# Two gather loops whose steps take two units of 128 edges, each with a block of its own, and 32 blocks read one pass earlier

### What is the reference?

```python
h = relu(layernorm(x))                                  # layer 0
agg = segment_sum(h[src], dst, N)
deg = segment_sum(ones, dst, N)
z = relu(agg / max(deg, 1) @ W_l.T + b_l + h @ W_r.T)
x1 = x + batchnorm(z) * gamma0 + beta0
h1 = relu(layernorm(x1))                                # layer 1, 8 heads of 64
Q, K, V = h1 @ Wq, h1 @ Wk, h1 @ Wv
s = exp(clip(sum_d(K[src] * Q[dst]) / 8, -5, 5))        # edges x heads
attn = segment_sum(V[src] * s, dst, N) / (segment_sum(s, dst, N) + 1e-6)
result = x1 + batchnorm(h1 + attn) * gamma1 + beta1
```

### What does the change do?

A table entry (an item) now stands for 128 edges and its own block. A step holds two items, which may have two different blocks; each engine loads an item's fields (new, PSUM half, column) from one table and branches once per item. In `attend`, TensorE also waits for the flush of the block whose PSUM half it reopens. `attended` reads blocks 0 to 31 of `x1` into `x1_kept`; `finish` reads the other 17.

```diff
-    GE = G * P
-    GROUPS = -(-E // GE)
-    ITERS = -(-(GROUPS + WINDOWS - 1) // U)
+    GROUPS = -(-E // P)
+    ITERS = -(-(GROUPS + WINDOWS - 1) // (U * G))
     STEPS = ITERS * U
-    TCH = -(-(STEPS + U) // P)
+    TCH = -(-(STEPS * G) // P)
     TS = TCH * P
+    NEW, PAR, COL, FIELDS = 0, 1, 2, 3
+    KEPT_FOURS = 8
+    KEPT = KEPT_FOURS * NB
...
         def flush_before(s):                                  # aggregate, VectorE
-            [new] = load_values(mybir.EngineType.DVE, new_t, s, 1, 1)
-            with dve.If(new):
+            news = load_fields(mybir.EngineType.DVE, G * s - 1, NEW, FIELDS * (G - 1) + 1)
+            for g in range(G):
+                with dve.If(news[g * FIELDS]):
...
                 s = i * U + u                                 # aggregate, TensorE
-                [par] = load_values(mybir.EngineType.PE, par_t, s, 1, D)
-                [new] = load_values(mybir.EngineType.PE, new_t, s, 1, 1)
-                with pe.If(new):
...
+                fields = load_fields(mybir.EngineType.PE, G * s, NEW, FIELDS * G)
                 for g in range(G):
+                    new, par, at = fields[g * FIELDS:(g + 1) * FIELDS]
+                    with pe.If(new):
+                        w = pe.value_load(win_t[0:1, ds(G * s + g, 1)], min_val=0, max_val=WINDOWS - 1)
+                        open_window(w, at, par)
+                    if g == 0:
+                        pe.wait_ge(hot_made, s + 1)
+                        pe.wait_ge(rows_in[u], (i + 1) * 16 * G)
...
         def flush_ended(s, i, u):                             # attend, VectorE
-                [new] = load_values(mybir.EngineType.DVE, new_t, s, 1, 1)
-                with dve.If(new):
...
+                fields = load_fields(mybir.EngineType.DVE, G * s - 2, PAR, FIELDS * G)
+                for g in range(G):
+                    par, at, new = fields[g * FIELDS:(g + 1) * FIELDS]
+                    with dve.If(new):
+                        dve.wait_ge(ps_made, s + U)
+                        alone(dve)
+                        flush(at, par)
...
         def total(s, i, u):                                   # attend, TensorE
-            [par] = load_values(mybir.EngineType.PE, par_t, s, 1, D)
-            [new] = load_values(mybir.EngineType.PE, new_t, s, 1, 1)
-            pe.wait_ge(clipped, s + 1)
-            with pe.If(new):
...
+            fields = load_fields(mybir.EngineType.PE, G * s, NEW, FIELDS * G)
             for g in range(G):
+                new, par, _ = fields[g * FIELDS:(g + 1) * FIELDS]
+                with pe.If(new):
+                    w = pe.value_load(win_t[0:1, ds(G * s + g, 1)], min_val=0, max_val=WINDOWS - 1)
+                    pe.wait_ge(flushed, w + 1)
...
+                if g == 0:
+                    pe.wait_ge(by_act, s + 1)
+                    pe.wait_ge(by_dve, s + 1)
...
+                        def fetch(w):                         # attended, SyncE
+                            sp.dma_start(x1_kept[:, ds(w * D, D)], x1_d[ds(w * P, P), :]).then_inc(x1_in, 16)
+
+                        with sp.Fori(0, KEPT_FOURS) as i:
+                            for b in range(NB):
+                                load(NB * i + b, b)
+                                fetch(NB * i + b)
...
+                        pool.wait_ge(x1_in, 16 * KEPT)        # finish, GpSimd
+                        with pool.Fori(0, KEPT_FOURS) as i:
                             for b in range(NB):
+                                shift_kept(NB * i + b)
```

More of the change, by code:

```diff
@@ L53, in build @@
     FOURS = WINDOWS // NB
-    assert WINDOWS * WIDTH < 1 << 15 and N <= OUTSIDE and WINDOWS == 2 * PAIRS + 1 == NB * FOURS + 1 and TS <= 512 and GROUPS <= 512 and D == 512
-    src_pad = nc.dram_tensor("src_pad", (GROUPS + 1, GE), I32).ap()
-    dst_pad = nc.dram_tensor("dst_pad", (GROUPS + 1, GE), I32).ap()
+    KEPT_FOURS = 8
+    KEPT = KEPT_FOURS * NB
+    assert WINDOWS * WIDTH < 1 << 15 and N <= OUTSIDE and WINDOWS == 2 * PAIRS + 1 == NB * FOURS + 1 and D == BANK
+    assert BANK < TS <= 2 * BANK and BANK < GROUPS <= 2 * BANK and REST_E and GROUPS + WINDOWS - 2 <= G * (STEPS - 1)
+    ends = nc.dram_tensor("ends", (GROUPS + 1, 2 * P), I32).ap()
     y_d = nc.dram_tensor("y_d", (WINDOWS * P, 2 * D), F16).ap()
@@ L78, in build @@
         sums = sb(life, "sums", [P, WINDOWS * WIDTH])
[L79 to L83, removed]
+        src_t = sb(life, "src_t", [P, TS], I32)
+        rel_t = sb(life, "rel_t", [P, TS])
+        tab_t = sb(life, "tab_t", [1, TS * FIELDS], I16)
+        win_t = sb(life, "win_t", [1, TS], I16)
         zero = sb(life, "zero", [1, D], F32R)
@@ L116, in prepare @@
                 pos = sb(ctx, "pos", [P, 1])
-                step = sb(ctx, "step", [P, TS])
+                item = sb(ctx, "item", [P, TS])
                 passed = sb(ctx, "passed", [P, TS])
@@ L122, in prepare @@
                 win = sb(ctx, "win", [1, TS])
+                odd = sb(ctx, "odd", [1, TS], I16)
                 grp_col = sb(ctx, "grp_col", [P, TCH], I32)
                 win_col = sb(ctx, "win_col", [P, TCH])
[L125 to L131, removed]
+                eidx = sb(ctx, "eidx", [P, TCH, 2 * P], I32)
+                rel = sb(ctx, "rel", [P, TCH, P])
+                idf = sb(ctx, "idf", [P, TCH, P])
+                ps_f = pb(ctx, "ps_f", [P, 2 * BANK])
+                ps_b = pb(ctx, "ps_b", [P, 2 * BANK])
+                ps_c = pb(ctx, "ps_c", [P, BANK])
+                ps_t = [pb(ctx, f"ps_t{k}", [P, BANK]) for k in range(2)]
                 filled, padded, got_first = sem("filled"), sem("padded"), sem("got_first")
@@ L136, in prepare @@
                 summed_b, table_row, cols_ps, cols_sb = sem("summed_b"), sem("table_row"), sem("cols_ps"), sem("cols_sb")
-                rows_got, masked, turned, stored = sem("rows_got"), sem("masked"), sem("turned"), sem("stored")
+                rows_got, masked, turned, stored = sems("rows_got", TCH), sem("masked"), sem("turned"), sem("stored")
                 chain = sem("chain")
+                tab = tab_t[:, :].rearrange("p (m f) -> p m f", f=FIELDS)
+                PER = BANK // P
+                quarters = [(table, c, min(c + PER, TCH)) for c in range(0, TCH, PER) for table in range(2)]
                 @nc_block()
@@ L143, in _ @@
                     def _(sp):
-                        sp.dma_start(first_i[:, :], dst[:].rearrange("(a e) -> a e", a=1)[:, 0:E:GE],
+                        sp.dma_start(first_i[:, :], dst[:].rearrange("(a e) -> a e", a=1)[:, 0:E:P],
                                      allow_slow_non_contiguous=True).then_inc(got_first, 16)
[L146 to L149, removed]
+                        for k, given in enumerate((src, dst)):
+                            sp.dma_start(ends[0:FULL, k * P:(k + 1) * P],
+                                         given[0:FULL * P].rearrange("(g e) -> g e", e=P)).then_inc(padded, 16)
+                        for k, given in enumerate((src, dst)):
+                            sp.dma_start(ends[FULL:FULL + 1, k * P:k * P + REST_E],
+                                         given[FULL * P:E].rearrange("(a e) -> a e", a=1)).then_inc(padded, 16)
                         sp.wait_ge(filled, 2)
[L151 to L154, removed]
+                        for k in range(2):
+                            sp.dma_start(ends[FULL:FULL + 1, k * P + REST_E:(k + 1) * P], fill[:, k, 0:TAIL]).then_inc(padded, 16)
+                        sp.dma_start(ends[GROUPS:GROUPS + 1, :], fill[:, :, :].rearrange("a k e -> a (k e)")).then_inc(padded, 16)
                     @block.gpsimd
@@ L164, in _ @@
                         nc.gpsimd.iota(part[:, :], pattern=[[0, 1]], base=0, channel_multiplier=1, **exact).then_inc(const, 1)
-                        nc.gpsimd.iota(step[:, :], pattern=[[1, TS]], base=0, channel_multiplier=0, **exact).then_inc(const, 1)
+                        nc.gpsimd.iota(item[:, :], pattern=[[1, TS]], base=0, channel_multiplier=0, **exact).then_inc(const, 1)
                         nc.gpsimd.iota(lane[:, :], pattern=[[1, P]], base=0, channel_multiplier=0, **exact).then_inc(const, 1)
@@ L169, in _ @@
                                                 base=0, pattern=[[-1, P]], channel_multiplier=1).then_inc(const, 1)
-                        pool.wait_ge(padded, 64)
+                        pool.wait_ge(padded, 16 * 7)
                         pool.wait_ge(cols_sb, 1)
                         for c in range(TCH):
[L174 to L177, removed]
+                            pool.indirect_dma_start(eidx[:, c, :], None, ends[:, :],
+                                                    bass.IndirectOffsetOnAxis(grp_col[:, c:c + 1], 0)).then_inc(rows_got[c], 16)
                     @block.tensor
@@ L182, in _ @@
                         pe.wait_ge(first_f, 1)
-                        nc.tensor.matmul(ps_f[:, 0:GROUPS], ones[0:1, :], first[0:1, :], start=True, stop=True).then_inc(first_b, 1)
```

(114 more changed lines are left out.)

58 lines of the change are left out of this document (20 added, 38 removed).

### Where does the old version spend its time?

How to read it: one execution, slowest core, us unless ns; L and a number is a source line. 1 busy time by engine, 2 the same in 40 slices (tenths; PEclk the granted TensorE clock), 3 DMA queues, 4 the chain that set the end, 5 groups by cost and what they waited for, 6 DMA issues and landing times. The chain is left out here.

```text
span 3491.9 us, 60633 instructions
## 1 busy us (share of the span) xinstructions
PE 2875.4 (82%) x12528; PEld 1716.8 (49%) x12529; DVE 2341.1 (67%) x4152; ACT 1579.1 (45%) x5772; POOL 1868.2 (54%) x1929
## 2 busy tenths in 40 slices
PE   4887776677777776799998999999999999999860
PEld 2442222222222222588885666666666666666510
DVE  4653333333333333655556999999999999999976
ACT  2540000000000000222225999999999999999830
POOL 1017777777777774111114555555555555555476
PEclk9997777777777776899999999999999999999985
DMA  2447777777777775344447999999999999999648
GB/s 88 147 137 208 208 208 208 207 208 206 208 208 208 207 207 153 119 145 147 146 149 273 321 323 325 320 322 325 319 325 322 323 322 322 322 323 321 234 141 282
DMA packets 263475, 828.03 MB, mean 237 GB/s; under 512 B 35237, under 2 KB 35239, under 8 KB 263402
## 3 DMA queue, kind: packets, MB, share of 16 engines
q0 software_dynamic: 197504, 693.22, 60.9%
q1 hardware_dynamic: 58910, 121.60, 10.5%
q10 hardware_dynamic: 7020, 12.80, 1.0%
HBM read 750.45 MB, written 77.83 MB: 237 GB/s over the span
## 5 line engine op out<-in xcount | busy, mean ns | idle before, releaser
L1067 POOL DMA_INDIRECT kv<-kv_d,src_t x880 | 826.7, 939 | 623.2 <-PE psw L1200 455.8
L1086 ACT ACTIVATE kv<-kv 128x64 f32<-128x64 f32 x4400 | 1098.4, 334 | 14.3
L822 POOL DMA_INDIRECT rows<-y_d,src_t x880 | 844.0, 959 | 485.5 <-issue 248.6
L909 PE MATMUL pss<-rows,hot 128*128 128x512 f16 x1760 | 566.4, 454 | 266.6 <-DMA rows<-y_d,src_t 242.6
L1198 PE MATMUL psa<-kv,hot 128*128 128x256 f32 x1760 | 567.6, 404 | 57.2 <-DVE score L1127 26.7
L1111 DVE TENSOR_TENSOR kv<-kv,ps_q 128x1024 f32<-128x1024 f32 x440 | 535.0, 1216 | 18.5 <-issue 9.5
L1200 PE MATMUL psw<-kv,hot 128*128 128x264 f32 x1760 | 536.4, 387 | 0.0
L1121 DVE TENSOR_REDUCE score<-kv 128x16 f32<-128x1024 f32 x440 | 533.5, 1213 | 0.0
L1007 ACT ACTIVATE var<-var 128x512 f32<-128x512 f32 x2 | 1.3, 629 | 1136.4 <-DVE var L994 1136.4
L1182 PE MATMUL ps_q<-sums,hotT 128*128 x1760 | 454.3, 381 | 5.2 <-DVE kv L1111 5.2
L1198 PEld LDWEIGHTS psa<-kv,hot 128*128 128x128 f32 x1760 | 298.6, 189 | 276.3 <-issue 240.8
(11 more groups left out here) (184 smaller groups left out, 3255.8 us busy)
## 6 DMA issues: line engine op xcount, KB each, us to landing
kv_d<-o_sb SPq DMA_DIRECT2D x49, 512.0 KB, 2.8
rows<-y_d,src_t POOLq DMA_INDIRECT x880, 3.7
kv<-kv_d,src_t POOLq DMA_INDIRECT x880, 5.4
y_d<-y SPq DMA_DIRECT2D x49, 256.0 KB, 2.0
x_d<-x_sb SPq DMA_DIRECT2D x49, 256.0 KB, 3.3
h_d<-h SPq DMA_DIRECT2D x49, 256.0 KB, 3.4
h1b<-h_d SPq DMA_DIRECT2D x49, 256.0 KB, 3.0
x1b<-x_d SPq DMA_DIRECT2D x49, 256.0 KB, 4.5
```

What stands on the lines that cost most here:

```text
L822: pool.indirect_dma_start(rows[:, u, g, :], None, y_d[0:N, :], bass.IndirectOffsetOnAxis(src_t[:, m:m + 1], 0)).then_inc(rows_in[u], 16)
L909: nc.tensor.matmul(pss[:, ds(par, D)], hot[:, u, g, :], rows[:, u, g, part * D:(part + 1) * D], start=False, stop=(g == G - 1 and part == ...
L1067: pool.indirect_dma_start(kv[:, u, g, 0:2 * D], None, kv_d[0:N, :], bass.IndirectOffsetOnAxis(src_t[:, m:m + 1], 0)).then_inc(rows_in[u], 16)
L1086: last = nc.scalar.mul(v, v, kv[:, u, g, 2 * D + h:2 * D + h + 1])
```

### How fast was the old version?

| Stretch of the profiled execution, us | PE | DVE | ACT | POOL | TensorE clock granted | DMA share |
|---|---|---|---|---|---|---|
| 500 to 1250 (first loop) | 540.91 | 261.76 | 0.00 | 569.07 | 0.75 | 0.73 |
| 1850 to 3200 (second loop) | 1285.42 | 1321.58 | 1211.95 | 777.62 | 0.99 | 0.91 |
| 3420 to 3492 (last pass) | 0.00 | 48.86 | 0.00 | 48.15 | 0.50 | 0.85 |

### What was expected?

The prediction took GpSimd's gather issue to pace the first loop and VectorE's multiplies the second, with ScalarE and TensorE nearly as full. Sum: 3492 - 60 - 75 - 23 + 5 + 7 + 3 = 3349 us; 3325 to 3400 us eight times in ten.

### Did it help?

The kernel now needs 25.2% more time.

The changed kernel takes 4372.58 us, the median of four runs (4369.98 to 4375.69), beside 3492.24 us before. The ratio is 1.2521, with a 95% interval of 1.2499 to 1.2542: 880 us slower.

What follows compares the result with a forecast made beforehand.

Steps and rivals of the forecast that it cites:

- the allowance for what is added: Both loops: wider field loads and second branch hide behind queued matmuls; 5 us allowed for steps where a block opens mid-step.
- The rival: Second loop: loads and second branch leave TensorE a 0.4 us bubble in each of 416 steps; 166 us, 3515 us; slower: 0.04.
- The second branch does hide: Both loops, TensorE between the two units' matmuls: the second branch was expected to hide behind two queued matmuls.
- The 24 steps fewer: Each loop goes from 440 to 416 steps: 60 us less in the GpSimd-paced first, 75 us in the VectorE-paced second.
- The last pass: Last pass, 92 us: with 32 of 49 blocks in place, bound by GpSimd's additions, 61 us and some 8 us; 23 us less.
- the reads in the pass before: Pass before the last: the reads moved there were allowed 3 us.
- The larger tables: Ahead of everything else: tables with 896 entries for 512, allowed 7 us, unpriced by a row.

### Why was the prediction wrong?

The main cause of the 880 us is that TensorE's sequencer, whose records in the trace are the register loads, branches, address arithmetic and waits, became the bound of both loops, above all by wider register loads. A load takes about 0.24 us per register (0.28 us for one, 0.99 us for four, 1.45 us for six). Per step of the second loop the change went from three registers to ten, 0.86 us to 2.44 us, where the sequencer had 0.66 us of rest (the time that it waited for VectorE's multiply). With nothing but the loads widened, the kernel before took 4088.15 us instead of 3491.17 us: 597 us, two thirds of the loss. The changed kernel with TensorE's registers per step cut from 6 to 4 in the first loop, and from 10 to 6 in the second, took 3804.35 us, 568 us less.

- **The step that failed** was the allowance for what is added. The prediction noted that "six fields are loaded where one or two were", but put these loads and the second branch at nothing, because the kernel before hides its loads behind the matmuls; its only 5 us were for steps in which a block opens in mid-step. That they hid was right (0.04 us between matmuls before), but the size of the rest that hid them was never read, nor the length of a load, which the trace of the kernel before has (0.28 us). Seven more registers are 1.6 us a step, and 0.66 us was free.
- **The rival was named and sized too small**: an idle gap on TensorE of 0.4 us per step of the second loop, for 166 us. The step grew by 1.64 us (3.14 to 4.78 us), and the gap came in the first loop as well. The chance of a slower kernel was given as 4%.
- **The second branch does hide**, as forecast: a second branch alone, with the old loads, gave 3494.12 us for 3491.17 us. But it uses up most of the same rest: the wait per step falls from 0.66 us to 0.26 us. With the changed kernel's loads cut to one register per item, 1.04 us per step, the second loop still took 1601.3 us for 1429.6 us, so the other work of the sequencer costs time once the rest is gone (there also 0.34 us for taking the values apart).
- **The remaining third of the loss** was not divided by a run of its own, but the sequencer's records in the traces before and after divide the second loop. Its step grew from 3.25 us (between 2200 and 3200 us) to 5.00 us (between 2200 and 4000 us) on average. In it, each with the short gap ahead of it, loads went from 1.04 us to 2.61 us, branches from 0.29 us to 0.58 us, and register operations, which form the addresses, from 0.96 us to 1.45 us: 2.35 us more, of which the rest took up 0.6 us.
- **The 24 steps fewer** (60 us and 75 us) are real in count, 832 gathers for 880 in each loop. They are worth the bound engine's time per step only while that engine stays the bound, and it didn't: GpSimd and VectorE, whose paces priced them, wait for TensorE after the change (GpSimd 362.7 us in the first loop and 1137.8 us in the second, VectorE 495.9 us in the second).
- **The first loop** lost 260 us. Between 500 and 1250 us TensorE's sequencer waited 186 us before, nearly all for gathers, and 40 us after, for one-hots, so it became the bound here too, though not without a break. Wider loads alone cost it 147 us; VectorE's doubled flush code, which no longer stays loaded from one iteration to the next, 24 us (with one flush body per step the kernel took 4351.3 us for 4372.58 us). The other 89 us stay unassigned; branches and register operations take 0.44 us more of the sequencer per step there. Meanwhile TensorE, idle more of the time, was granted a lower clock: 0.75 of 2.4 GHz on average between 500 and 1250 us before, 0.63 after, so nearer to its lower level of 1.2 GHz, and a matmul's median rose from 379 to 588 ns. What the clock adds to the loss wasn't tried apart.
- **The last pass was right**: 18.5 us less in the last two passes for 20 us forecast, and 16 us with that part alone (3476.4 us). GpSimd's wait for loads in it fell from 35.2 us to 5.8 us. That the sum came so near has some luck: the last pass itself won 18.4 us for 23 us forecast, and the reads in the pass before cost nothing for 3 us allowed. The larger tables cost 4.9 us for 7 us allowed.

The changed kernel in a stretch of the first loop (stretch and its length in us, busy us and instructions of PE, PEld, DVE, ACT and POOL, granted clock, DMA share, GB/s):

```profile
500.00:1250.00 750.00, 498.72 (x1736) 180.57 (x1737) 206.17 (x443) 0.00 (x0) 429.96 (x451) 0.63 0.56 159
```

Its timeline in the same stretch shows the gap (start us, us, engine, instruction; idle before):

```profile
902.55 1.03 PE L912 MATMUL pss<-rows,hot 128*128 128x512 f16 x2 [0.94 <-DVE hot L840]
...
905.80 1.03 PE L912 MATMUL pss<-rows,hot 128*128 128x512 f16 x2 [1.34 <-issue]
...
911.54 1.03 PE L912 MATMUL pss<-rows,hot 128*128 128x512 f16 x2 [0.95 <-issue]
```

"issue" ahead of the first matmul of a step is the reader's sign: no release is awaited, the sequencer is still busy with loads and branches. Even at 902.55, where VectorE's one-hot is named as the releaser, the sequencer's records run on without a gap up to the first matmul; its real waits for one-hots are the 40 us above.

### What carries over to other kernels?

Give each engine's sequencer a budget per step like any other engine: count the registers that it loads (0.24 us each here), its branches and its address arithmetic, and read from the trace how long it still waits. Work that hides today hides only up to that rest (0.66 us here), and several small additions share it. Fewer, finer steps pay only if the control per step does not grow; where it must, carry fewer values per item rather than one load with many fields. Packing two values into one register is not free: with TensorE's registers per step cut further in this way, from 4 to 2 in the first loop and from 6 to 4 in the second, the kernel won only 20 us more, as taking the values apart is the sequencer's work too.

### What did the runs show of the hardware?

- One load instruction for six registers takes 1.45 us, five times one of one register (0.28 us): joining loads saves little, some 0.05 us per register (all on TensorE).
- A branch holds TensorE's sequencer for 0.207 us and VectorE's for 0.056 us (medians).
- A register operation on TensorE's sequencer is recorded with 32 to 51 ns, but takes about 0.11 us with the gap ahead of it (0.96 us for some 8.4 of them per step of the second loop before).
- A loop with longer code can stall at its end: VectorE's first loop stood still 3.33 us per iteration with two flush bodies per step, and 0.26 us with one. With a second body that was shorter it did not stall (0.23 us). The Trainium skill, "Runtime: NRT & Kernel Launch", section "Instruction fetch mechanics", says that a taken branch to a target outside the loaded pages waits for a DMA fetch; the trace agrees, with 285 packets on the instruction queue for 32. TensorE's longer loops showed no such stall (less than 0.1 us at their ends).
